# Weighing and summing the last two blocks' attention outputs on VectorE instead of ScalarE

## The diff under test

For blocks 6 and 7 ScalarE no longer weighs the outputs. VectorE takes each of the four parts from PSUM with one multiply-add: even experts add onto `x1`, odd ones onto a 128x128 part of `terms`, and after 16 experts one addition joins the two. A group's sum stands one step after its matmuls in VectorE's order. The PSUM banks of block 6 from its tenth group on, and of block 7 up to its last group, alternate between 4 and 2, each group waiting for the sum that last read its bank.

```diff
+SUMMED = 6
...
+SUM_STEPS = [step for j in range(TILES) for step in [f"e{E0 * j + n}" for n in range(E0)] + [f"whole{j}"]]
...
     def out_bank(b, k):
-        if b == NBLK - 1:
-            return bank[2 if last_pairs(k) and k % 2 else 4]
-        return bank[4] if b >= SECOND_BANK else bank[4 + k % 2]
-
-    def last_pairs(k):
-
-        return k < TILES * 4 - 1
+        if b >= SUMMED:
+            return 2 if k % 2 and (b, k) > (SUMMED, 7) and (b, k) != (NBLK - 1, 15) else 4
+        return 4 if b >= SECOND_BANK else 4 + k % 2
+
+    def out_read(n):
+
+        b, k = divmod(n, 16)
+        return sum_dve.at(b - SUMMED, f"e{4 * k + 3}") if b >= SUMMED else out_act.at(b, f"e{4 * k + 3}")
+
+    def added(b):
+        return sum_dve.at(b - SUMMED, "whole3") if b >= SUMMED else out_dve.at(b, "whole3")
...
         def project_out(b, k):
...
-            if b == NBLK - 1 and k == 1:
-                w.wait_ge(*attn_act.at(b, "q2"))
-            else:
-                one = b == SECOND_BANK and k > 0 or b == SECOND_BANK + 1 or b == NBLK - 1 and (k == 0 or not last_pairs(k))
-                n = 16 * b + k - (1 if one else 2)
-                if n >= 0:
-                    w.wait_ge(*out_act.at(n // 16, f"e{4 * (n % 16) + 3}"))
+            before = [n for n in range(16 * b + k) if out_bank(*divmod(n, 16)) == out_bank(b, k)]
+            if before:
+                w.wait_ge(*out_read(before[-1]))
+            elif out_bank(b, k) == 2:
+                w.wait_ge(*attn_act.at(NBLK - 1, "q2"))
...
+        def sum_out(b, k):
+
+            s, j, four = sum_dve, k // 4, k % 4
+            ob, odd = bank[out_bank(b, k)], terms[0].rearrange("p a b -> p (a b)")[:, 0:P]
+            w.wait_ge(loaded["x1"], 16)
+            w.wait_ge(*attn_dve.at(b, "w_out"))
+            w.wait_ge(*added(b - 1))
+            w.wait_ge(*out_pe.at(b, f"g{k}"))
+            for i in range(4):
+                n = 4 * four + i
+                share = w_out[b % 2][:, j, n:n + 1]
+                to = odd if n % 2 else x1[:, TILES * b + j, :]
+                if n > 1:
+                    w.wait_ge(*s.at(b - SUMMED, f"e{E0 * j + n - 2}"))
+                elif j > 0:
+                    w.wait_ge(*s.at(b - SUMMED, f"whole{j - 1}"))
+                if n == 1:
+                    e.tensor_scalar(odd, ob[:, col(i)], share, None, ALU.mult).then_inc(
+                        *s.up(b - SUMMED, f"e{E0 * j + n}"))
+                else:
+                    e.scalar_tensor_tensor(out=to, in0=ob[:, col(i)], scalar=share, in1=to, op0=ALU.mult,
+                                           op1=ALU.add).then_inc(*s.up(b - SUMMED, f"e{E0 * j + n}"))
+            if four == 3:
+                whole = x1[:, TILES * b + j, :]
+                w.wait_ge(*s.at(b - SUMMED, f"e{E0 * j + E0 - 1}"))
+                e.tensor_tensor(whole, whole, odd, ALU.add).then_inc(*s.up(b - SUMMED, f"whole{j}"))
...
             if 0 <= g + 3 < NZ0:
                 scale_input(g + 3)
+            b, k = block_at(g, PROJ_OUT + 1, 16)
+            if b >= SUMMED:
+                sum_out(b, k)
...
             b, k = block_at(g, PROJ_OUT + 1, 16)
-            if b >= 0 and k % 2:
+            if 0 <= b < SUMMED and k % 2:
                 add_out(b, k // 2)
...
             b, k = block_at(g, PROJ_OUT, 16)
-            if b >= 0:
+            if 0 <= b < SUMMED:
                 weigh_out(b, k)
```

More of the change, by code:

```diff
@@ L432, in build @@
     out_dve = signal("out_dve", *OUT_STEPS)
+    sum_dve = signal("sum_dve", *SUM_STEPS)
     cond_pe = signal("cond_pe", "first", "second", "turned", "base", "bias")
@@ L715, in project_out @@
             es = slice(4 * four, 4 * four + 4)
-            ob = out_bank(b, k)
+            ob = bank[out_bank(b, k)]
             await_weights(w)
             w.wait_ge(*attn_dve.at(b, "lo"))
-            if b == NBLK - 1 and k == 1:
-                w.wait_ge(*attn_act.at(b, "q2"))
-            else:
-                one = b == SECOND_BANK and k > 0 or b == SECOND_BANK + 1 or b == NBLK - 1 and (k == 0 or not last_pairs(k))
-                n = 16 * b + k - (1 if one else 2)
-                if n >= 0:
-                    w.wait_ge(*out_act.at(n // 16, f"e{4 * (n % 16) + 3}"))
+            before = [n for n in range(16 * b + k) if out_bank(*divmod(n, 16)) == out_bank(b, k)]
[3 more added lines that the diff above has]
+                w.wait_ge(*attn_act.at(NBLK - 1, "q2"))
             hi, lo = oh[b % 2][:, col(j)], ol[b % 2][:, col(j)]
@@ L779, in turned_2 @@
             w.wait_ge(*feat_act.at(b, "f1"))
-            w.wait_ge(*out_dve.at(b, "whole3"))
+            w.wait_ge(*added(b))
             for j in range(TILES):
@@ L907, in tile_gate @@
             elif t == 1:
-                w.wait_ge(*out_act.at(NBLK - 1, "e55"))
+                w.wait_ge(*out_read(16 * NBLK - 3))
             e.matmul(bank[1 + t % 2], xt[t % 2], w_ff[:, expert_of[t], 0:2 * HID], start=True, stop=True).then_inc(
@@ L926, in tile_down @@
             else:
-                w.wait_ge(*out_act.at(NBLK - 1, "e63"))
+                w.wait_ge(*out_read(16 * NBLK - 1))
             for i in range(2):
@@ L1223, in attention_weights @@
             if b > 1:
-                w.wait_ge(*out_dve.at(b - 2, "whole3"))
+                w.wait_ge(*added(b - 2))
             e.tensor_tensor(w_out[b % 2], w_tok[b % 3], bc(second_inverse(b), E0), ALU.mult).then_inc(
@@ L1502, in map_tiles @@
             if phase == 2:
-                w.wait_ge(*out_dve.at(NBLK - 1, "whole3"))
+                w.wait_ge(*added(NBLK - 1))
             w.wait_ge(*pick_dve.at(LAST_BLOCKS[phase], "filled"))
```

## The computation

```python
o = jnp.einsum('bts,bsh->bth', attn, v).reshape(n, h)
z = jnp.einsum('ne,nh->enh', w, o)              # w: tokens x 16 experts
out = jnp.einsum('enh,ehc->nc', z, o_proj)
...
x = x + _L0_ffn_ref(_L0_cond_ref(x, ...), ...)  # the first layer: x1 in the kernel
x = x + _L1_ffn_ref(_L1_cond_ref(x, ...), ...)
```

## Where the time went without the edit

| | |
|---|---|
| three runs | 786.39, 787.1, 791.21 us |
| profiled execution: time / span | 789.33 us / 787.5 us |
| mean granted TensorE clock | 0.971 |
| TensorE matmul busy | 656.4 us (83%) |
| VectorE busy | 618.7 us (79%) |
| ScalarE busy | 539.5 us (69%) |
| GpSimd busy | 509.3 us (65%) |

### Profiler output for the unedited kernel

One profiled execution on the slowest core, in us unless ns is written; L12 is line 12 of the kernel. 1 busy time (PEld: TensorE's weight loads), 2 busy tenths in 40 slices (PEclk: granted clock), 3 DMA queues, 4 the chain that ended last, 5 costly groups with the idle time before them and its releaser, 6 DMA issues.

```text
span 787.5 us, 12280 instructions
## 1 busy us (share of the span) xinstructions
PE 656.4 (83%) x3092; PEld 488.2 (62%) x3092; DVE 618.7 (79%) x1776; ACT 539.5 (69%) x1531; POOL 509.3 (65%) x464
## 2 busy tenths in 40 slices
PE   2132787999999999999799999997776987989992
PEld 1020665877878778778578767775454665656661
DVE  2998988889999999999979976977679778462344
ACT  4454444677988888888468778767777677656771
POOL 3887799797796996977845334554223166677653
PEclk9999999999999999999889999999979899999996
DMA  7601586756557656576267665216012132233366
GB/s 225 226 1 55 138 183 146 181 157 143 160 135 167 135 138 166 141 138 164 79 137 195 153 142 158 81 48 228 28 45 74 45 99 61 71 85 89 89 208 200
DMA packets 91780, 100.60 MB, mean 128 GB/s; under 512 B 8496, under 2 KB 67152, under 8 KB 91584
## 3 DMA queue, kind: packets, MB, share of 16 engines
q1 hardware_dynamic: 85856, 86.71, 43.0%
q0 software_dynamic: 5856, 13.12, 5.1%
HBM read 66.36 MB, written 33.44 MB: 127 GB/s over the span
## 4 chain that ended last, share of the span: by engine, by line
PE 33%; DVE 25%; POOL 19%; issue 11%; ACT 11%; DMA 1%; SPq 0%; POOLq 0%; DVEq 0%; ACTq 0%
POOL av_l L2063 10%; POOL zl_l L2069 5%; PE bank L668 4%; PE bank L669 4%; PE bank L675 4%; PE bank L595 3%; PE bank L909 3%; ACT terms L1867 3%; POOL planes L2126 3%; DVE sc_l L1052 2%; DVE z_l L1206 2%; DVE osum_l L1093 2%; PE bank L727 2%; PE bank L729 2%; PE bank L728 2%
## 5 line engine op out<-in xcount | busy, mean ns | idle before, releaser
L2069 POOL TENSOR_TENSOR zl_l<-z_l,zh_l 128x512 fp32r<-128x512 f32 x128 | 165.0, 1292 | 100.2 <-ACT zh_l L1817 95.7
L1867 ACT ACTIVATE terms<-bank,w_out_l 128x128 f32<-128x128 f32 x512 | 165.0, 507 | 48.8 <-PE bank L729 47.2
L2063 POOL TENSOR_TENSOR av_l<-sc_l,kd_l 128x512 f32<-128x512 f32 x126 | 151.3, 1224 | 18.4 <-ACT sc_l L1759 11.1
L668 PE MATMUL bank<-zh_l,wqkvhi_l 128*128 128x512 f32 x384 | 156.8, 408 | 7.2 <-ACT zh_l L1817 5.8
L669 PE MATMUL bank<-zh_l,wqkvlo_l 128*128 128x512 f32 x384 | 154.1, 401 | 0.0
L675 PE MATMUL bank<-zl_l,wqkvhi_l 128*128 128x512 f32 x384 | 114.4, 406 | 9.8 <-POOL zl_l L2069 9.6
L2126 POOL DMA_INDIRECT planes<-res_l,dest_l x71 | 70.1, 988 | 65.7 <-ACT res_l L1984 39.5
L1817 ACT ACTIVATE zh_l<-z_l 128x512 fp32r<-128x512 f32 x128 | 85.3, 667 | 33.3 <-DVE z_l L1206 24.9
L1206 DVE TENSOR_TENSOR z_l<-bank,w_all_l 128x512 f32<-128x512 f32 x128 | 87.0, 681 | 6.9 <-POOL zl_l L2069 4.3
L668 PEld LDWEIGHTS bank<-zh_l,wqkvhi_l 128*128 128x128 f32 x384 | 73.7, 192 | 27.7 <-issue 10.6
L675 PEld LDWEIGHTS bank<-zl_l,wqkvhi_l 128*128 128x128 f32 x384 | 70.6, 190 | 32.6 <-POOL zl_l L2069 17.0
(11 more groups left out here) (302 smaller groups left out, 1445.0 us busy)
## 6 DMA issues: line engine op xcount, KB each, us to landing
w_all_l<-w_rows SPq DMA_DIRECT2D x128, 256.0 KB, 3.6
sorted<-zero_row SPq DMA_DIRECT2D x30, 585.0 KB, 7.4
xs_l<-sorted SPq DMA_DIRECT2D x71, 65.0 KB
pw_rows<-pw_row_l SPq DMA_DIRECT2D x32, 128.0 KB, 2.6
pw_l<-pw_rows SPq DMA_DIRECT2D x8, 512.0 KB, 4.0
parts_l<-planes SPq DMA_DIRECT2D x8, 512.0 KB, 4.6
w_ff_l<-in_w_ff SPq DMA_DIRECT2D x8, 384.0 KB, 6.5
xT_l<-in_xT SPq DMA_DIRECT2D x8, 256.0 KB, 3.8
```

Of the source, the lines that this page charges most:

```text
L668: e.matmul(bank[i], wqkv[0][:, k, i, :], zh[n % RING], start=k == 0, stop=False)
L1867: e.activation(terms[four // 2][:, :, n % 8], ob[:, col(i)], ACT.Copy, bias=0.0, scale=w_out[b % 2][:, j, n:n + 1]).then_inc(*out_act.up(b ...
L2063: e.tensor_tensor(dst, p, v, ALU.mult).then_inc(*av_made.up(av_count(b, n)[0], "av"))
L2069: e.tensor_tensor(zl[n % RING], z[n % 3], zh[n % RING].bitcast(F32), ALU.subtract).then_inc(*z_split.up(n, "z"))
```

## Forecast, written ahead of the run

VectorE was taken to be nearly full from 490 to 520 us, ScalarE the busier from 550 to 590. From 787 us, 3 us lost in block 6 and 10 us regained on the chain gave 780 us, range 771 to 789.

## Timing with the edit

Change in run time: +1.5%.

The kernel takes 800.34 us (median of four runs, 798.75 to 802.65) against 789.15 us for the kernel before on the same chip: a ratio of 1.0152, 95% interval 1.0124 to 1.018, so 12 us slower. The text goes by the ratio; the two medians differ by 11.2 us. The profiled execution took 802.65 us, its span is 800.8 us.

A forecast was written before the change was run, and what follows sets the result against it.

The forecast's parts named there:

- 41 us leave ScalarE: Blocks 6 and 7: 128 of ScalarE's 512 weighed products, 0.32 us each, leave it, 41 us.
- VectorE ends 10 to 18 us heavier: From about 500 to 624 us: VectorE loses 21.5 us of reductions and gains 31 to 39 us of sums.
- The price of one multiply-add: Blocks 6 and 7 on VectorE: one 128x128 multiply-add from PSUM takes 0.23 to 0.29 us.
- the first nine groups of block 6, with one bank, lose 3 us: Around 490 to 520 us, VectorE nearly full: block 6's one-bank groups add 2.5 to 4.5 us, taken as 3 us lost.
- two thirds of the weighing's 15 us on the chain come back, 10 us: After 535 us: of some 15 us of ScalarE's weighing on the chain of waits, 10 us are regained.
- the sums have room on VectorE from 550 to 590 us: Blocks 6 and 7, 550 to 590 us: VectorE, busy 10.98 and 14.20 of 20 us, has room for the sums.
- TensorE, held up from 570 to 590 us at 0.77 of its clock, would be let go on: From 570 to 590 us: TensorE waits for the bank at 0.77 clock; two banks in turn let it go on.
- The way to slower that was named: TensorE and feature stages wait for VectorE's queue in nearly every step: 18 us less some 12, 793 us; over 1% slower 0.11.

## Afterwards

### Why the prediction was wrong

The forecast was 780 us, 771 to 789; measured were 800.34 us against 789.15 before, 1.52% slower.

The main cause: the weighing was moved to the engine that had less room and whose order puts it behind long chains. VectorE became 14.4 us heavier (618.7 to 633.1 us busy), and its sums now release the PSUM bank into which TensorE writes next: TensorE stood idle 27.4 us for them, where it had waited 6.7 us for ScalarE. With half of the multiply-adds left out and all else as changed, VectorE was busy 615.8 us and the kernel took 790.92 us, 0.13% above the kernel before (interval -0.13% to 0.39%): with VectorE no heavier than before, no loss can be told. With all of the work, but most of the bank waits taken away (more banks, and the first nine sums in the step of their matmuls; 5.5 us of waiting left), the loss went from 1.52% to 0.85%: somewhat under half of it came through the bank, with intervals (1.24 to 1.8 and 0.55 to 1.15) that only just do not overlap. Added work of that size that nobody waits for cost 0.55% in the old kernel (0.28 to 0.82). So both the load and the place are needed for the 12 us; whether they do more together than one by one is within the noise.

Step by step:

- That 41 us leave ScalarE and that VectorE ends 10 to 18 us heavier: right, 41.5 us and 14.4 us, though ScalarE's busy time as a whole fell by 36.1 us, 539.5 to 503.4, and not by the 45 that weighing and copies of x add up to. The price of one multiply-add, 0.23 to 0.29 us, was right as well: one lasts 0.343 us, but the next starts 0.26 us later, and a group of four takes 1.12 us. By the Trainium skill's "VectorE: DVE Perf Modes", section "The TRN2 errata", a VectorE operation from PSUM takes 120 cycles and one per column at 0.96 GHz; for 128 columns that is an estimate of 0.258 us, and the trace's spacing of 0.26 us agrees, its duration of 0.343 us does not.
- That the first nine groups of block 6, with one bank, lose 3 us: this is the step that failed first. They lost 13.6 us: TensorE waited 11.3 us for sums there, where it had waited 2.0 us for ScalarE, and 3.4 us more went in slower matmuls. The 3 us were added work, and work of that size alone did cost these groups 3.0 us in the old kernel; they left out that a sum stood one step after its matmuls in VectorE's order, behind statistics and a chain of ten small operations, while ScalarE had weighed a group soon after its matmuls. With the sums put into the same step, at the same load, those groups lost 0.2 us. So place and order made this part.
- That two thirds of the weighing's 15 us on the chain come back, 10 us: failed. The weighing stayed on the chain, 20 us of it now on VectorE. Behind the one-bank groups 7.8 us were regained up to block 7's first group, and 6.8 us lost again in block 7. The term also rested on a misread row: from 570 to 590 us, where the prediction has TensorE waiting for the bank, the kernel before shows no wait for one, as block 7 had its two banks already and all of TensorE's waits for the weighing in the last blocks, 5.8 us, lie before 569 us. The second bank gave 3.7 us of that gain by itself; with the new banks and ScalarE weighing, the kernel was 0.26% faster (interval 0.01% to 0.5%).
- That the sums have room on VectorE from 550 to 590 us, by its busy 10.98 and 14.20 of 20 us: failed, a mean over 20 us said nothing of one step. Two banks let TensorE be one group ahead, and two steps needed more: 4.5 us of waiting at block 7's second group, 6.5 at its twelfth, where the small operations that place the experts' tiles share the queue. With block 7 alone on VectorE that second wait returned, 6.5 us, and with it a loss of 0.66%.
- That TensorE, held up from 570 to 590 us at 0.77 of its clock, would be let go on: there the changed kernel was granted 0.91, but 0.94 and 0.89 from 490 to 550 us, where it had been 1.00, and 0.83 instead of 0.93 from 590 to 610. The prediction put no term on this. Behind an idle stretch of 2.0 us in block 6 the clock fell to 0.51 and 0.63, and 3.4 us went without any wait for a bank. The Trainium skill's "Perfetto Trace Analysis", section "Matmul Optimizations", says that this engine scales its power by utilization; the trace agrees in this stretch. Over the kernel the same matmuls took 661.1 us instead of 656.4, 4.7 us more.
- The way to slower that was named, TensorE and the feature stages waiting for VectorE's queue, came nearest, with a chance of 0.11 for over 1% slower; but TensorE waited for a sum at 12 of the 32 groups and not in nearly every step, and its 793 us counted load less relief and had no term for the waits.

What stays open: how much ScalarE's relief is worth by itself. It shows only beside the second bank and reduced sums, and no run took it apart. Nor did a run separate the slower clock from the waits ahead of it; the kernel with more banks and all of the work had its matmuls in 654.8 us, less than before, and was still 0.85% slower, so the clock is not the whole.

### What to carry to other kernels

In this kernel work that freed a buffer for TensorE was better left with the engine that could do it at once, even where that engine was the busier on average. Before moving such work, ask at which place of the other engine's fixed order it would stand, and what stands ahead of it. If it has to move, shorten the queue ahead of it or give the producer another buffer first, and expect the added work to cost something besides: here even work that nobody waited for cost about a quarter of its length, 4.3 of 16.4 us (2.2 to 6.5). A busy share over several steps does not show whether one step has room.

### What the runs showed of the hardware

- Four multiply-adds of 128x128 from PSUM with a scalar per partition took VectorE 1.12 us, and the same four scalings took ScalarE 1.27 us. At this size the move to VectorE saves an eighth per group, not a multiple. The final addition, both operands in SBUF, took 0.292 us; the same section of the Trainium skill's "VectorE: DVE Perf Modes" has (N + 151) / 0.96 ns for such an fp32 addition, an estimate of 0.291 us, and the trace agrees.
- Sixteen multiply-adds into two accumulators and one addition (4.8 us by these durations) cost VectorE more than the two reductions of 128x1152 that they replaced, 1.345 us each: for VectorE, reducing many columns in one instruction was the cheaper form of the sum.
- A short wait of TensorE can cost again behind it. After 2.0 us of idle time two matmuls of 512 columns took 1.91 us instead of 1.02, with the clock granted at 0.51 and 0.63 over 8 us (1.2 of 2.4 GHz is the lower of its two levels) instead of 1.00.
